# A two-layer graph attention kernel: the transposes of the probabilities leave TensorE for DMAs and VectorE, and the value product lags the scores by two row tiles

## The diff under test

The blocks of `probs` are no longer transposed by TensorE. SyncE moves each masked chunk of 128x512 with four DMAs inside the on-chip memory, so that the four 32-row quadrants of a chunk come to stand side by side on the 32 partitions of one quadrant of `moved`; VectorE then transposes blocks of 32x32 into `probsT`, which lies in SBUF. To make this come out right, score bank c holds the columns of every fourth group of 32. The rests `probsT_lo` and `yT_lo` are now made by GpSimd, `yT_hi` by ScalarE. `probs` and `probsT` have one buffer, `moved` has two; the value product of a tile follows the scores two tiles later. The key phase transposes pairs of tiles straight from `x_all`, and its parts are spread between the last tiles of the layer ahead and the first tiles of the layer. The core of the diff:

```diff
 @block.sync
+            def move_quadrants(l, s, b):
+                g = l * T + s
+                for c in range(C):
+                    sp.wait_ge(masked, C * g + c + 1)
+                    if c == 0 and not (isinstance(s, int) and g < 2):
+                        sp.wait_ge(probsT_ready, C * (g - 1))
+                    for a in range(A):
+                        sp.dma_start(moved[c * BLK:(c + 1) * BLK, b, a, :],
+                                     probs[a * BLK:(a + 1) * BLK, c * BANK:(c + 1) * BANK]
+                                     ).then_inc(quads_moved[b], 16)
...
+                with sp.Fori(2, T // 2 - 1) as u:
+                    for b in range(2):
+                        move_quadrants(l, 2 * u + b, b)
+                        load_adj(2 * u + b + 2, b)
+                        if last:
+                            store_out(2 * u + b - 4, b)
 @block.gpsimd
+            def split_probsT(l, t, j):
+                pool.wait_ge(probsT_hi_ready, C * (l * T + t) + j + 1)
+                nc.gpsimd.tensor_tensor(probsT_lo[:, j, :], probsT[:, j, :], probsT_hi[:, j, :].bitcast(F32),
+                                        ALU.subtract).then_inc(probsT_split, 1)
+            def step(l, s, b, split_next=True, values=True, finishing=True):
+                if split_next:
+                    split_y(l, s + 1, 1 - b)
+                if finishing:
+                    add_x(l, s - 3, 1 - b)
+                if values:
+                    split_probsT(l, s - 2, 0)
+                    split_probsT(l, s - 2, 1)
+                if finishing and l == L - 1:
+                    add_resid(s - 3, 1 - b)
+                if values:
+                    split_probsT(l, s - 2, 2)
+                    split_probsT(l, s - 2, 3)
+                if finishing and l == L - 1:
+                    inverse_std(s - 3, 1 - b)
 @block.scalar
+            def round_probsT(l, t, j):
                 g = l * T + t
+                act.wait_ge(probsT_ready, C * g + j + 1)
...
+                    act.wait_ge(probsT_used, C * (g - 1) + j + 1)
+                    act.wait_ge(probsT_split, C * (g - 1) + j + 1)
+                nc.scalar.copy(probsT_hi[:, j, :], probsT[:, j, :]).then_inc(probsT_hi_ready, 1)
+            def exponentials(l, s, b):
+                g = l * T + s
                 act.wait_ge(neg_max_ready, g + 1)
+                if not (isinstance(s, int) and g == 0):
+                    act.wait_ge(quads_moved[1 - b], moves_done(g - 1, 1 - b))
                 for c in range(C):
-                    nc.scalar.activation(probs[:, b, c * BANK:(c + 1) * BANK], scores[:, c, :], ACT.Exp,
+                    nc.scalar.activation(probs[:, c * BANK:(c + 1) * BANK], scores[:, c, :], ACT.Exp,
                                          bias=neg_max[:, b:b + 1], accum_out=bank_sum[:, b, c:c + 1]
                                          ).then_inc(probs_ready, 1)
+            def step(l, s, b, split_next=True, values=True, finishing=True, scoring=True):
+                if split_next:
+                    round_y(l, s + 1, 1 - b)
+                if finishing:
+                    scale_pv_lo(l, s - 3, 1 - b)
+                if values:
+                    for j in range(C):
+                        round_probsT(l, s - 2, j)
+                if scoring:
+                    exponentials(l, s, b)
 @block.vector
                 for c in range(C):
-                    cols = slice(c * BANK, (c + 1) * BANK)
+                    chunk = probs[:, c * BANK:(c + 1) * BANK].rearrange("p (m r) -> p m r", r=BLK)
+                    allowed = adj_sb[:, b, :].rearrange("p (m c r) -> p c m r", c=C, r=BLK)[:, c, :, :]
                     dve.wait_ge(probs_ready, C * g + c + 1)
-                    nc.vector.tensor_tensor(probs[:, b, cols], probs[:, b, cols], adj_sb[:, b, cols],
-                                            ALU.mult).then_inc(masked, 1)
+                    nc.vector.tensor_tensor(chunk, chunk, allowed, ALU.mult).then_inc(masked, 1)
-            def probsT_rest(l, t, q):
-                dve.wait_ge(probsT_hi_ready, Q * (l * T + t) + q + 1)
-                nc.vector.tensor_tensor(probsT_lo[:, q, :], tp[:, BANK_OF_GROUP[q], :],
-                                        probsT_hi[:, q, :].bitcast(F32), ALU.subtract
-                                        ).then_inc(probsT_split, 1)
+            def transpose_probs(l, t, b):
+                g = l * T + t
+                dve.wait_ge(quads_moved[b], moves_done(g, b))
+                for j in range(C):
+                    if not (isinstance(t, int) and g == 0):
+                        dve.wait_ge(probsT_split, C * (g - 1) + j + 1)
+                    nc.vector.transpose(
+                        probsT[:, j, :].rearrange("p (m a q) -> p a m q", m=JB, a=A),
+                        moved[:, b, :, j * P:(j + 1) * P].rearrange("p a (m r) -> p a m r", m=JB)
+                    ).then_inc(probsT_ready, 1)
+            def step(l, s, b, values=True, finishing=True, scoring=True):
+                if values:
+                    transpose_probs(l, s - 2, b)
+                    invert_sum(l, s - 2, b)
+                if finishing:
+                    add_values(l, s - 3, 1 - b)
                 if scoring:
+                    maximum(l, s, b, 0)
+                if finishing:
+                    leaky_relu(l, s - 3, 1 - b)
+                if scoring:
+                    for c in range(1, C):
                         maximum(l, s, b, c)
                     negate_max(l, s, b)
+                if last and finishing:
+                    statistics(s - 3, 1 - b)
...
+                        normalise(s - 4, b)
+                    aggregate(1 - b)
                 if scoring:
+                    mask(l, s, b)
 @block.tensor
-            def transpose_probs(l, t, b, q):
...
+                with pe.Fori(2, T // 2 - 1) as u:
                     for b in range(2):
-                        step(l, 2 * u + b, b)
+                        score(l, 2 * u + b, b)
+                        weigh(l, 2 * u + b - 2, b)
```

More of the change, by code:

```diff
@@ L43, in gat_resnorm_kernel @@
     C = N // BANK
-    Q = C
+    A = P // BLK
     JB = BANK // P
[L46 to L49, removed]
+    U = T // 2
+    X_PARTS = [(0, 2), (2, 6), (6, 10), (10, T)]
     WARM_UP = 12
-    XB = 4
-    assert L == 2 and K == 2 and C == 4 and T % 2 == 0 and T >= 8 and 2 * D == BANK
+    assert L == 2 and K == 2 and C == 4 and A == 4 and T == 16 and 2 * D == BANK
     x_dram = x.rearrange("(t p) d -> p t d", p=P)
@@ L154, in gat_resnorm_kernel, with wT, wT_bank, y_bank @@
         inv_std_ready = sem("inv_std_ready")
-        last_resid_ready = sem("last_resid_ready")
         normed_ready = sem("normed_ready")
[L161 to L175, removed]
+        w_raw = moved[:, 0, :, :].rearrange("p (l k) c -> p l k c", l=L)
+        def wT(l, h):
+            return (a[:, 2 * l + h, :].rearrange("p (m k) -> p m k", m=K) for a in (probsT_hi, probsT_lo))
+        def wT_bank(l, h):
+            return pv[:, h, :] if l == 0 else scores[:, 2 + h, :]
+        m_bank = [scores[:, 0, :], scores[:, 2, :]]
+        def y_bank(n, f):
+            return scores[:, 2 * (n % 2) + f, :]
         def by_k(bank):
             return bank.rearrange("p (k i) -> p k i", k=K)
+        def pair_cols(u):
+            return slice(2 * u * P, 2 * (u + 1) * P)
+        def keys_of_bank(keys, k, c):
+            return keys[:, k, :].rearrange("p (m c r) -> p c m r", c=C, r=BLK)[:, c, :, :]
+        def moves_done(g, b):
+            return 8 * A * C * (g - b) + 16 * A * C
         block = ctx.enter_context(nc.Block())
@@ L199, in _, with store_out @@
+            def store_out(t, b):
+                sp.wait_ge(normed_ready, t + 1)
+                sp.dma_start(out_dram[t], normed[:, b, :]).then_inc(out_stored[b], 16)
             load_x(0)
+            load_w(0)
             load_x(1)
-            load_w(0)
             load_x(2)
             load_x(3)
-            for l in range(1, L):
-                load_w(l)
+            load_w(1)
             load_adj(0, 0)
             load_adj(1, 1)
[L208 to L222, removed]
+            sp.wait_ge(wT_ready, 4)
@@ new lines, in _ @@
+            sp.wait_ge(wa_split, L)
+            for l in range(L):
+                last = l == L - 1
+                for s in range(4):
+                    move_quadrants(l, s, s % 2)
+                    load_adj(s + 2, s % 2)
+                with sp.Fori(2, T // 2 - 1) as u:
[4 more added lines that the diff above has]
+                            store_out(2 * u + b - 4, b)
+                for s in range(T - 2, T):
+                    move_quadrants(l, s, s % 2)
+                    if last:
+                        store_out(s - 4, s % 2)
+                    else:
+                        load_adj(s + 2 - T, s % 2)
@@ new lines, in _ @@
+            split_wa(0)
+            split_wa(1)
+            for l in range(L):
+                split_y(l, 0, 0)
```

(302 more changed lines are left out.)

538 lines of the change are left out of this document (117 added, 421 removed).

## What the kernel has to compute

```python
def _gat_layer(x, W, adj):
    proj = x @ W
    Wh, Ws = jnp.split(proj, 2, axis=-1)
    scores = Wh @ Ws.T
    a = jax.nn.softmax(scores, axis=-1) * adj
    out = a @ Wh
    out = out + x
    return jax.nn.leaky_relu(out, NEG_SLOPE)

def _L0_gnn_ref(inputs, adj, W_stack):
    x = inputs
    for l in range(W_stack.shape[0]):      # 2 layers
        x = _gat_layer(x, W_stack[l], adj)
    return x

x = _layernorm(x + _L0_gnn_ref(x, adj, L0_gnn_W_stack), axis=-1)
```

## Baseline

| | kernel before |
|---|---|
| timed, median of 3 | 485.5 us |
| span of the profiled execution | 483.9 us |
| TensorE busy | 473.5 us (98%) |
| VectorE busy | 372.7 us (77%) |
| ScalarE busy | 206.9 us (43%) |
| GpSimd busy | 58.6 us (12%) |
| granted clock of TensorE | 1.00 in all stretches but the last (0.90) |
| DMA over the span | 81 GB/s, queue of SyncE 22.4% |
| a DMA of 1,024 KB from issue to landing (median) | 4.8 us |
| a DMA of 128 KB from issue to landing (median) | 1.7 us |

### Its profile

How to read it: one execution, slowest core, us unless ns; L and a number is a source line. 1 busy time by engine, 2 the same in 40 slices (tenths; PEclk the granted TensorE clock), 3 DMA queues, 4 the chain that set the end, 5 groups by cost and what they waited for, 6 DMA issues and landing times.

```text
span 483.9 us, 8427 instructions
## 1 busy us (share of the span) xinstructions
PE 473.5 (98%) x2740; PEld 412.2 (85%) x2740; DVE 372.7 (77%) x779; ACT 206.9 (43%) x517; POOL 58.6 (12%) x117
## 2 busy tenths in 40 slices
PE   7999999999999999999999999999999999999995
PEld 6988888888888888888999888888888888888884
DVE  4868777777777877777688687878888888888784
ACT  5822444444333444443666244333344443444451
POOL 1300000000000000000022001111111111111103
PEclk9999999999999999999999999999999999999998
DMA  8302021222222222222200022222222222222100
GB/s 290 145 1 81 16 87 78 87 87 87 87 87 87 87 87 87 87 88 87 86 4 1 1 87 89 98 98 98 87 98 98 98 98 98 98 80 72 56 12 33
DMA packets 9586, 39.03 MB, mean 81 GB/s; under 512 B 864, under 2 KB 4960, under 8 KB 5472
## 3 DMA queue, kind: packets, MB, share of 16 engines
q1 hardware_dynamic: 9568, 38.80, 22.4%
HBM read 36.70 MB, written 2.10 MB: 80 GB/s over the span
## 4 chain that ended last, share of the span: by engine, by line
PE 95%; DMA 2%; DVE 1%; issue 0%; SPq 0%; ACT 0%; POOLq 0%; DVEq 0%; POOL 0%
PE pv L779 23%; PE scores L734 12%; PE scores L730 12%; PE scores L732 12%; PE pv L770 12%; PE tp L753 12%; DMA x_all<-in_x_dram 2%; PE tp L668 1%; PE scores L705 1%; PE scores L707 1%; PE scores L706 1%; PE tp L721 1%; PE tp L722 1%; PE tp L723 1%; PE scores L773 1%; PE scores L775 1%
## 5 line engine op out<-in xcount | busy, mean ns | idle before, releaser
L779 PE MATMUL pv<-wh,probsT_hi 128*128 128x512 f32 x480 | 177.8, 407 | 0.0
L336 ACT CAST probsT_hi<-tp 128x512 fp32r<-128x512 f32 x128 | 72.0, 588 | 199.9 <-PE tp L753 199.9
L770 PE MATMUL pv<-wh,probsT_lo 128*128 128x256 f32 x480 | 129.9, 281 | 0.0
L487 DVE TENSOR_TENSOR probsT_lo<-tp,probsT_hi 128x512 fp32r<-128x512 f32 x128 | 85.5, 689 | 43.6 <-ACT probsT_hi L336 43.1
L779 PEld LDWEIGHTS pv<-wh,probsT_hi 128*128 128x128 f32 x480 | 90.2, 188 | 17.2
L730 PE MATMUL scores<-keys_hi,yT_hi 128*128 128x512 f32 x256 | 102.5, 400 | 0.0
L464 DVE TENSOR_REDUCE bank_max<-scores 128x1 f32<-128x512 f32 x128 | 85.5, 687 | 21.4 <-PE scores L734 21.4
L734 PE MATMUL scores<-keys_hi,yT_lo 128*128 128x512 f32 x256 | 100.2, 391 | 0.0
L732 PE MATMUL scores<-keys_lo,yT_hi 128*128 128x512 f32 x256 | 99.8, 390 | 0.0
L342 ACT ACTIVATE probs<-scores,neg_max 128x512 f32<-128x512 f32 x128 | 86.5, 696 | 22.7 <-DVE neg_max L469 22.7
L770 PEld LDWEIGHTS pv<-wh,probsT_lo 128*128 128x128 f32 x480 | 91.0, 190 | 1.2
(11 more groups left out here) (87 smaller groups left out, 418.1 us busy)
## 6 DMA issues: line engine op xcount, KB each, us to landing
adj_sb<-in_adj_dram SPq DMA_DIRECT2D x32, 1024.0 KB, 4.8
out_dram<-normed SPq DMA_DIRECT2D x16, 128.0 KB, 1.7
x_all<-in_x_dram SPq DMA_DIRECT2D x1, 1408.0 KB, 9.0
w_raw<-in_L_gnn_W_stack_dram SPq DMA_DIRECT2D x2, 512.0 KB, 6.8
x_all<-in_x_dram SPq DMA_DIRECT2D x1, 384.0 KB, 4.4
x_all<-in_x_dram SPq DMA_DIRECT2D x2, 128.0 KB, 2.1
```

The costliest lines, as they stand in the source:

```text
L336: nc.scalar.copy(probsT_hi[:, q, :], tp[:, BANK_OF_GROUP[q], :]).then_inc(probsT_hi_ready, 1)
L487: nc.vector.tensor_tensor(probsT_lo[:, q, :], tp[:, BANK_OF_GROUP[q], :], probsT_hi[:, q, :].bitcast(F32), ALU.subtract).then_inc(probsT_s ...
L770: nc.tensor.matmul(bank[:, 0:D], lo, wh[:, rows, 0:D], start=False, stop=False)
L779: mm = nc.tensor.matmul(bank, hi, wh[:, rows, :], start=first, stop=final)
```

## Forecast, written ahead of the run

The prediction took TensorE to bound the row tiles, with VectorE and GpSimd close behind and the moves hidden: 485.5 - 58 + 10 + 3 = 440.5 us. It predicted 440 us, 427 to 472 in 8 of 10 cases.

## Timing with the edit

New time over old: 1.071, so slower.

The changed kernel takes 520.1 us (median of 4 runs, 518.99 to 521.33) against 485.5 us before (4 runs): a ratio of 1.071, 95% interval 1.070 to 1.073. It is slower by 34.5 us; the forecast was 440 us.

What follows compares the result with a forecast made beforehand.

Steps and rivals of the forecast that it cites:

- the length of an issue: SyncE's on-chip moves in each tile: sixteen issues of 0.35 us each, 5.6 us of SyncE a tile.
- the loop from one tile's exponentials to the next: Row tiles, single `probs` buffer: exponential, mask, issues and landing take 8.7 us, staying hidden inside the tile's 11.4 us.
- the landing: End of a tile's moves, before the next exponentials may overwrite `probs`: 1.7 us.
- counter-case: On-chip moves holding the queue 0.7 us each: loop 14.3 us, 1.4 us a tile over today's, about 531 us; slower 0.18.
- What TensorE gives up: Row tiles: transposes of the probabilities leave TensorE, 1.81 us a tile, 58 us in all, leaving 11.07 us a tile.
- VectorE and GpSimd: Row tiles: block transposes 0.69 us, GpSimd rests 1.45 us each; both engines near TensorE's 11.07, so 11.4 us a tile.
- The drain: Behind the last tile: 3 us longer, since values lag by two tiles.
- (-58 + 10): All tiles: 58 us saved on TensorE's transposes, 10 us given back because a tile takes 11.4 rather than 11.07 us.

## Afterwards

### Why the prediction was wrong

- **The main cause.** The changed kernel is slower because each tile's exponentials wait until all sixteen on-chip moves of the tile ahead have landed, since `probs` has one buffer, and the moves leave SyncE one every 0.63 us. The loop exponential, mask, sixteen moves, landing takes 13.1 us, more than the 12.85 us that a tile took before, so the 1.5 to 1.8 us a tile that TensorE was relieved of came back as waiting. With the exponentials waiting chunk by chunk, all moves kept, the kernel took 464.1 in place of 520.1 us; with 4 of the 16 moves, 451.8, which is faster than the 485.5 before. A second buffer for `probs`, which the kernel before had, was not tried.
- **The step that failed: the length of an issue.** The forecast costed a move at 0.35 us, read from loads and stores between HBM and the chip that stood alone, made the loop from one tile's exponentials to the next 0.7 + 0.7 + 5.6 + 1.7 = 8.7 us, and called it hidden behind the 11.4 us of a tile. An issue of a move on the chip measured 0.59 us with 0.04 between two, also with half the bytes (0.59) and with 128 rows in place of 32 (0.60); the same shape read from HBM had 0.42, and that kernel took 455.2 us. Fifteen issues at that pace are 9.4 us where the forecast had 5.6 for sixteen (its landing, counted from the issue, already held the last one), which adds 3.8 us to the loop; the landing, 2.05 in place of 1.7 us, and the hand-overs add another 0.6. The form of the loop was right, the price of its main term was not. The forecast's counter-case was this very loop at 0.7 us a move (14.3 us a tile, 531 us), given a chance of 18%. That 531 lies close to 520.1 is in part luck: the measured loop is 1.2 us shorter, and the edges of the layers, which the counter-case left as they were, are 26 us longer.
- **On issue time** the Trainium skill, page "DMA: Bandwidth & Descriptors", section "Issuing engines are not separate DMA queues", calls the time to initiate a DMA usually small relative to the DMA itself. Here it is not small: 0.59 of the 2.0 us from issue to landing is the issue, and sixteen in a row are 10 of the loop's 13.1 us; the measurement decides.
- **On the landing** the page "SBUF — State Buffer" of the Trainium skill, section "The DMA setup-cost knee", puts a roughly fixed 2 us on every transfer. The traces agree roughly: counted from the issue, 64 KB on the chip landed after 2.0 us, 32 KB after 1.8, and the stores of 128 KB before the change after 1.7.
- **What TensorE gives up: right.** TensorE's transposes were read as 58 us of the chain, 1.81 us a tile, leaving 11.07. With a quarter of the moves and the keys read in whole rows a tile took 11.08 us. The 58 us came from a share rounded to a whole per cent (12%), so the agreement to 0.01 us is partly chance.
- **VectorE and GpSimd: right in price, wrong in effect.** Forecast were 0.69 us for a block transpose and about 1.45 for a rest on GpSimd; measured 0.678 and 1.311. The forecast let them raise a tile to 11.4 us, and 11.35 was measured with a quarter of the moves, but for another reason: score matmuls that read the keys in runs of 32 columns, 0.27 us a tile. That the two figures agree is luck.
- **The drain: 3 us forecast, far too little.** The edges of the layers are 26 us longer than before, and still 23 us longer with a quarter of the moves. Part is work that only changed place: with values two tiles behind, more value products lie behind the last exponentials, and the first three steps of a layer, with fewer or none, took 8.6, 10.0 and 10.1 us with a quarter of the moves, 5.4 us a layer under three full ones. In that kernel 32 tiles at 12.85 - 11.35 = 1.5 us would save 48 us, and 33.9 were saved, so about 14 us are a true loss at the edges. TensorE's waits there for rests of the values, behind the last scores of each layer, came to 7.2 us. In the changed kernel TensorE stood 7.1 us idle for such a rest behind the last scores of all; in that idle time its granted clock fell to the lower of its two levels (0.50, 1.2 in place of 2.4 GHz) and stayed there from 493.3 to 500.1 us, where a value matmul of 512 columns took 0.63 us against 0.39 directly after. The clock does not explain the edge between the layers: with a quarter of the moves it was 1.00 all through it, and that edge took 46.5 us all the same, against 38.9 before the change. How the 14 us divide between the lag and the new order of the key phase was not tried.
- **The miss taken apart.** The forecast had the tiles 48 us shorter (-58 + 10) and the drain 3 us longer. In the traces the 30 steps between tiles are 9.7 us longer and the edges of the layers 25.9 us. So of the 80 us between 440.5 and 520.1, about 58 lie in the steps, which is the loop of the moves, and about 23 at the edges.

### What to carry to other kernels

Price a chain of small transfers like this one by its issues: count them, take the length of an issue from one of the same kind (source and target both on the chip and directly behind another, if that is what is planned), and add mask, issues and landing up to a loop wherever a single buffer ties the next tile to the last. Where such a loop is too long, waiting by chunk and not by tile lets the issues overlap the next tile's work; here that alone was worth 56 us. A lag of one more tile moves value work behind the last exponentials of each layer, and the waits that this leaves there belong in the sum.

### What the runs showed of the hardware that was not expected

- An issue from on-chip to on-chip memory lasted 0.59 to 0.60 us whether it moved 32 or 64 KB, on 32 or 128 rows; from HBM in the same shape 0.42 us. The first of each four, behind a wait, was 0.07 us shorter in either case (0.52 and 0.35).
- A matmul that reads its 512 moving columns (the streamed operand, here the keys) as 16 runs of 32 took 0.011 us longer than one that reads them in one run (401 against 390 ns).
- VectorE operations beside a busy GpSimd became longer: the normalisation of 128x256 took 0.41 us before and 0.96 now (min/median/max in ns, first before, then after), and the leaky ReLU went from a median of 426 to 646 ns. In the changed kernel the two normalisations with no long GpSimd operation beside them took 0.41 us, the other 14 a median of 1.03; a block transpose took 0.67 us (median) with or without one.

```profile
L527 DVE TENSOR_SCALAR normed<-resid,mean_var,inv_std x16: 396/414/416, 310.7 to 481.4; 128x256 f32<-128x256 f32 x16
```

```profile
L542 DVE TENSOR_SCALAR normed<-resid,mean_var,inv_std x16: 412/964/1160, 340.8 to 517.0; 128x256 f32<-128x256 f32 x16
```

The Trainium skill, page "SBUF — State Buffer", section "Who interferes with whom", has the two engines share one port pair, held by one instruction at a time when VectorE reads two on-chip inputs or works in a two-port mode. The trace agrees for the leaky ReLU, which reads `pv_sum` twice, and for the block transposes with their one input. It also agrees the other way round: 24 of GpSimd's rests of the queries (`yT_lo`) began while VectorE was masking, which reads two on-chip inputs, and took a median of 0.83 us against 0.74 for the other eight, while the masks kept their 0.69. That the normalisation ran in a two-port mode no run here shows. None of the operations of VectorE that became longer was on the chain that sets the time.
